# One attention layer and a mixture of experts: value products in batches of eight tiles, the corner tiles added by GpSimd, and experts without transposes

## The diff under test

Heads: the tile of four lower diagonal parts comes first in its group of 17 and not last, has four neighbouring diagonal tiles in it, and goes to a buffer of its own; GpSimd clears its upper parts and adds each 128x128 part into the matching probability tile, so that the products of line 356 go. Value products come for eight tiles at a time, six score tiles later. The maximum's items are spread over 17 score tiles by a list of 0, 1 and 2. Ahead of head 0, 4 items of head 1 are done instead of 12. Set-up: all value rows and the next-key scores come ahead of the first item; the stacking transfers are split between the queues of SyncE and GpSimd. Experts: gate and up products use the weights as the stationary side, 128 columns at a time, so that the hidden tile comes out turned and the transposes go; the expert's weights are copied into a two-slot buffer by ScalarE (gate) and VectorE (up). In the routing some of VectorE's work goes to GpSimd and the gates are made later; in the last sum ScalarE, GpSimd and VectorE each take a part.

```diff
+FIRST_LEAD = 4
 MSLOTS = 4
 SBANKS = 3
-LAG = 4
-FIRST_LAG = 2
-PSLOTS = PER_GROUP
+LAG = 6
+VALUE_KEYS = 2
+PSLOTS = T
+WHOLE = NC * T
...
-        items += [("max", 1, j) for j in range(LEAD, PAIRS)]
+        items += [("max", 1, j) for j in range(LEAD if h else FIRST_LEAD, PAIRS)]
...
+ITEMS_AHEAD = (1, 1, 2, 1, 1, 1, 0, 1, 1, 2, 1, 0, 2, 1, 1, 0, 1)
+DUE = list(itertools.accumulate(ITEMS_AHEAD * NC))
+DUE = [d + (n >= TILES // NC - 1) for n, d in enumerate(DUE)]
...
-                if i == T:
-                    for c in range(NC):
-                        t = TPC * c + g
-                        last = nc.tensor.matmul(bank[:, c * P:(c + 1) * P], k_low[s][0:LOW_ROWS, t * P:(t + 1) * P],
+                if i == 0:
+                    for r in range(TPC):
+                        t = TPC * g + r
+                        last = nc.tensor.matmul(bank[:, r * P:(r + 1) * P], k_low[s][0:LOW_ROWS, t * P:(t + 1) * P],
                                                 q_low[s][0:LOW_ROWS, t * P:(t + 1) * P],
                                                 start=True, stop=True)
                 else:
-                    kb, c = TPC * g + i // NC, i % NC
+                    kb, c = TPC * g + (i - 1) // NC, (i - 1) % NC
...
-            def pe_values(pe, hd, n):
-                s, (g, i) = hd.slot, divmod(n, PER_GROUP)
-                bank, src = pv_ps[0], probs[:, n % PER_GROUP]
-                if n == 0:
+            def pe_values(pe, hd, kb):
+                s, g, r = hd.slot, kb // TPC, kb % TPC
+                if kb == 0:
                     pe.wait_ge(v_ready, hd.h + 1)
                     pe.wait_ge(o_read, hd.h + 1)
-                if i == T:
-                    pe.wait_ge(picked, hd.h * (T + TPC) + (g + 1) * (TPC + 1))
-                    for c in range(NC):
-                        last = nc.tensor.matmul(bank[32 * c:32 * c + 32, g * P:(g + 1) * P],
-                                                v_head[s][:, TPC * c + g, :], src[:, c * P:(c + 1) * P],
-                                                start=False, stop=True, skip_group_check=True)
-                else:
-                    kb, c = TPC * g + i // NC, i % NC
-                    if c == 0:
-                        pe.wait_ge(s_read, hd.h * TILES + (n + NC + NC))
-                        pe.wait_ge(picked, hd.h * (T + TPC) + (g * (TPC + 1) + i // NC + 1))
-                    last = nc.tensor.matmul(bank[32 * c:32 * c + 32, :], v_head[s][:, kb, :], src,
-                                            start=(kb == 0), stop=True, skip_group_check=True)
-                last.then_inc(p_free, 1)
+                pe.wait_ge(s_read, hd.h * TILES + (tile_of(kb, NC - 1) + 1 + NC))
+                pe.wait_ge(picked, hd.h * T + (kb + 1))
+                for c in range(NC):
+                    nc.tensor.matmul(pv_ps[0][32 * c:32 * c + 32, :], v_head[s][:, kb, :], probs[:, (NC * kb + c) % PSLOTS],
+                                     start=(kb == 0), stop=True, skip_group_check=True).then_inc(p_free, 1)
+            def values_at(kb):
+                return tile_of(kb - kb % VALUE_KEYS + VALUE_KEYS - 1, NC - 1) + LAG
+            def tile_of(kb, c):
+                return kb // TPC * PER_GROUP + 1 + NC * (kb % TPC) + c
...
-                                               at * TILES < (n + 1) * (PAIRS + 1)):
+                                               at * (PAIRS + 1) < DUE[n] * max(PAIRS + 1, len(items))):
...
-                    if n == LAG - 1 and hd.h > 0:
-                        pe_last_values(pe, Head(hd.h - 1))
+                    for kb in range(T):
+                        if hd.h > 0 and n == values_at(kb) - TILES:
+                            pe_values(pe, Head(hd.h - 1), kb)
                     if hd.h == NH - 1 and n == NEXT_ADDED_AT:
                         pe_next_values(pe)
-                    if n >= LAG + FIRST_LAG and n - LAG - FIRST_LAG == NC - 1:
-                        for m in range(NC):
-                            pe_values(pe, hd, m)
-                    for g in range(TPC):
-                        for r in range(TPC):
-                            first = g * PER_GROUP + r * NC
-                            end = first + NC + (1 if r == TPC - 1 else 0)
-                            if n == end - 1 + LAG and first > 0:
-                                for m in range(first, end):
-                                    pe_values(pe, hd, m)
+                    for kb in range(T):
+                        if n == values_at(kb):
+                            pe_values(pe, hd, kb)
...
-                    act.wait_ge(p_free, hd.h * TILES + (n + 1))
-                    nc.scalar.activation(probs[:, n % PER_GROUP], score_bank(hd, n)[:], ACT.Exp,
-                                         scale=SCALE).then_inc(s_read, 1)
+                    g, i = divmod(n, PER_GROUP)
+                    group, m = hd.h * NC + g, g * T + i - 1
+                    if i == 0 and group >= 2:
+                        act.wait_ge(picked, (group - 1) * TPC)
+                    if i > 0:
+                        act.wait_ge(p_free, hd.h * WHOLE + (m + 1))
+                    nc.scalar.activation(low_probs[:, group % 2] if i == 0 else probs[:, m % PSLOTS],
+                                         score_bank(hd, n)[:], ACT.Exp, scale=SCALE).then_inc(s_read, 1)
...
+                    group = hd.h * NC + g
+                    low = low_probs[:, group % 2]
                     for i in range(TPC + 1):
-                        n = g * PER_GROUP + (NC * i + g if i < TPC else T)
+                        n = g * PER_GROUP if i == 0 else tile_of(TPC * g + i - 1, g)
                         pool.wait_ge(s_read, hd.h * TILES + (n + NC + 1))
                         pool.sem_inc(tiles_seen, 1)
-                        if i < TPC:
-                            v = probs[:, n % PER_GROUP, i * P:(i + 1) * P]
-                            nc.gpsimd.affine_select(out=v, in_=v, compare_op=ALU.is_ge, fill=0.0, base=-2,
-                                                    pattern=[[-1, P]], channel_multiplier=1).then_inc(picked, 1)
-                        else:
-                            v = probs[:, n % PER_GROUP, :].rearrange("p (t q) -> p t q", q=P)
+                        if i == 0:
+                            v = low.rearrange("p (t q) -> p t q", q=P)
                             nc.gpsimd.affine_select(out=v, in_=v, compare_op=ALU.is_ge, fill=0.0, base=0,
                                                     pattern=[[0, TPC], [1, P]],
-                                                    channel_multiplier=-1).then_inc(picked, 1)
+                                                    channel_multiplier=-1).then_inc(low_picked, 1)
+                        else:
+                            kb = TPC * g + i - 1
+                            v = probs[:, (NC * kb + g) % PSLOTS, (i - 1) * P:i * P]
+                            nc.gpsimd.affine_select(out=v, in_=v, compare_op=ALU.is_ge, fill=0.0, base=-2,
+                                                    pattern=[[-1, P]], channel_multiplier=1).then_inc(up_picked, 1)
+                            pool.wait_ge(low_picked, group + 1)
+                            pool.wait_ge(up_picked, hd.h * T + kb + 1)
+                            nc.gpsimd.tensor_tensor(v, v, low[:, (i - 1) * P:i * P], ALU.add).then_inc(picked, 1)
...
-                stack_keys(sp, Head(0), first_keys)
+                stack_keys(sp, Head(0), WIDE_RUN, first_keys)
                 wait_queries(sp, 2)
-                stack_queries(sp, Head(0), 0, S // 2, first_half)
+                stack_queries(sp, Head(0), WIDE_RUN, 0, S // 2, first_half)
...
+                for c in range(NC):
+                    values(c)
...
+                next_scores()
                 for i, item in enumerate(FIRST_ITEMS):
-                    if i in VALUES_AT:
-                        values(1 + VALUES_AT.index(i))
-                    if i == NEXT_SCORES_AT:
-                        next_scores()
...
+                def keep_values(c):
+                    act.wait_ge(vt_full, c + 1)
+                    nc.scalar.activation(v_nxt[:, cols(c)], pv_ps[0][:], ACT.Copy).then_inc(a_row, 1)
+                    act.wait_ge(row_full, c + 1)
+                    nc.scalar.activation(v_rows[:, TPC * c:TPC * (c + 1)].rearrange("p t c -> p (t c)"), pv_ps[1][:],
+                                         ACT.Copy).then_inc(a_row, 1)
...
+                def times_next_key(c):
+                    pool.wait_ge(q_whole, c + 1)
+                    pool.wait_ge(by_cos, c + 1)
+                    a, b = c * BANK, min((c + 1) * BANK, S - 1)
+                    nc.gpsimd.tensor_tensor(nxt[:, a:b], qu[:, a:b], kf[:, a + 1:b + 1], ALU.mult).then_inc(g_prod, 1)
                 wait_keys(pool)
+                stack_keys(pool, Head(0), OTHER_RUNS, more_keys)
+                wait_queries(pool, 2)
+                stack_queries(pool, Head(0), OTHER_RUNS, 0, S // 2, more_half)
```

(166 more changed lines are left out.)

120 lines of the change are left out of this document (62 added, 58 removed).

## What the kernel has to compute

```python
Q, K, V = x @ Wq, x @ Wk, x @ Wv                  # per head: (2048, 8)
term1 = einsum('bhqd,bhkd->bhqk', Q, K)
term2 = einsum('bhqd,kd->bhqk', Q, r)             # r: sinusoids by position
term3 = einsum('hd,bhkd->bhk', u, K)
term4 = einsum('hd,kd->hk', v, r)
scores = (term1 + term3 + rel_shift(term2 + term4)) / sqrt(8)
x = layernorm(x + softmax(scores) @ V @ Wo + bo)
logits = x @ router_w.T;  topv, topi = top_k(logits, 2);  gates = softmax(topv)
ffn = sum over the 2 experts of gate * ((silu(x @ gw.T) * (x @ uw.T)) @ dw.T)
out = layernorm(x + ffn)
```

## Baseline

| what | us |
|---|---|
| median of 3 runs (lowest to highest) | 1118.02 (1117.55 to 1119.4) |
| the profiled execution: its time, its span | 1117.88, 1116.1 |

### Its profile

The page is one execution under the profiler, slowest core; times in us unless marked ns, Lnnn a source line. Parts: engine busy times, 40 slices in busy tenths (PEclk is TensorE's granted clock), DMA queues, the critical chain, the costliest instruction groups (busy, mean ns, idle before and its releaser), DMA issues. The chain is left out here.

```text
span 1116.1 us, 19897 instructions
## 1 busy us (share of the span) xinstructions
PE 1018.1 (91%) x6818; PEld 438.6 (39%) x6818; DVE 833.5 (75%) x1593; ACT 679.4 (61%) x1325; POOL 219.9 (20%) x463
## 2 busy tenths in 40 slices
PE   6598999999999999999999999999999962999990
PEld 2253434343434334343434344333433231565650
DVE  5679888888888888888888888888884848222325
ACT  6312777777777777777677776777777743333332
POOL 7100111111111111111111111111111100455540
PEclk9776999999999999999999999999999985899995
DMA  8461020202111020202011020202110015111103
GB/s 220 50 199 45 1 54 1 54 3 53 25 30 41 15 54 2 55 2 53 15 41 38 17 55 1 54 2 53 31 39 11 4 62 205 34 39 41 39 31 115
DMA packets 23241, 52.57 MB, mean 47 GB/s; under 512 B 8460, under 2 KB 10892, under 8 KB 22248
## 3 DMA queue, kind: packets, MB, share of 16 engines
q1 hardware_dynamic: 18056, 42.35, 14.0%
q0 software_dynamic: 3936, 7.62, 2.5%
q10 hardware_dynamic: 1152, 1.35, 0.4%
HBM read 35.30 MB, written 12.98 MB: 43 GB/s over the span
## 5 line engine op out<-in xcount | busy, mean ns | idle before, releaser
L499 ACT ACTIVATE probs<-s_ps 128x512 f32<-128x512 f32 x1088 | 571.1, 604 | 249.7 <-PE s_ps L338 144.0
L428 DVE TENSOR_REDUCE red<-mx_ps 128x1 f32<-128x512 f32 x1024 | 634.7, 683 | 110.2 <-PE mx_ps L270 85.4
L365 PE MATMUL pv_ps<-probs,v_head 128*32 128x512 f32 x2048 | 272.8, 605 | 0.2 <-POOL probs L523 0.2
L267 PE MATMUL mx_ps<-k_up,q_up 111*128 111x512 bf16 (+3 forms) x640 | 225.9, 360 | 16.5 <-DMA q_up<-split 15.1
L338 PE MATMUL s_ps<-q_up,k_up 114*128 114x512 bf16 (+3 forms) x640 | 219.3, 349 | 1.3 <-ACT probs L499 1.3
L264 PE MATMUL mx_ps<-k_low,q_low 96*128 96x512 bf16 (+2 forms) x576 | 201.3, 351 | 3.2 <-DVE red L428 2.5
L341 PE MATMUL s_ps<-q_low,k_low 99*128 99x512 bf16 (+3 forms) x576 | 198.0, 346 | 4.1 <-ACT probs L499 2.0
L523 POOL TENSOR_SCALAR_AFFINE_SELECT probs<-probs 128x128 f32<-128x128 f32 x256 | 75.7, 296 | 613.3 <-ACT probs L499 612.1
L264 PEld LDWEIGHTS mx_ps<-k_low,q_low 96*128 96x128 bf16 x576 | 56.3, 98 | 146.9 <-DVE red L428 112.6
L267 PEld LDWEIGHTS mx_ps<-k_up,q_up 111*128 111x128 bf16 x640 | 63.1, 99 | 92.6 <-DVE red L428 48.8
L1439 DVE TENSOR_TENSOR hid<-sg,s_ps 128x512 f32<-128x512 f32 x39 | 26.8, 688 | 84.7 <-PE s_ps L1247 84.7
(11 more groups left out here) (219 smaller groups left out, 730.7 us busy)
## 6 DMA issues: line engine op xcount, KB each, us to landing
o_scratch<-o_head SPq DMA_DIRECT2D x13, 256.0 KB, 3.2
wg<-gate_cols SPq DMA_DIRECT2D x1, 2048.0 KB, 8.1
wu<-up_cols SPq DMA_DIRECT2D x1, 2048.0 KB, 12.5
wd<-down_cols SPq DMA_DIRECT2D x1, 2048.0 KB, 9.3
back<-y_rows SPq DMA_DIRECT2D x4, 512.0 KB, 5.4
q_scratch<-split SPq DMA_DIRECT2D x1, 1536.0 KB, 6.7
r_scratch<-split SPq DMA_DIRECT2D x1, 1536.0 KB, 9.9
k_scratch<-split SPq DMA_DIRECT2D x1, 1536.0 KB, 13.6
```

The lines of the kernel that those rows point to most:

```text
L267: last = nc.tensor.matmul(bank[:, left:BANK], q_up[s][0:UP_MAX_ROWS, t * P:(t + 1) * P], k_up[s][0:UP_MAX_ROWS, k0 + left:k0 + BANK], star ...
L365: last = nc.tensor.matmul(bank[32 * c:32 * c + 32, :], v_head[s][:, kb, :], src, start=(kb == 0), stop=True, skip_group_check=True)
L428: nc.vector.reduce_max(red[:, s, j // NC, j % NC:j % NC + 1], bank, AX.X).then_inc(mx_read, 1)
L499: nc.scalar.activation(probs[:, n % PER_GROUP], score_bank(hd, n)[:], ACT.Exp, scale=SCALE).then_inc(s_read, 1)
```

## Forecast, written ahead of the run

The prediction took TensorE to set the pace in the heads and the experts' loop. It summed 35 us (heads), 10 (expert blocks) and 11 (set-up, routing, last sums) to 56 us saved: 1062 us, range 1042 to 1090.

## On the chip

New time over old: 0.9622, so faster.

The changed kernel takes 1076.01 us (median of 4 runs, 1075.06 to 1076.64) against 1117.94: a ratio of 0.9622, 95% interval 0.9605 to 0.9639. It is 41.9 us faster, about three quarters of the forecast 56 us; the parts of that sum came out quite differently. The profiled execution took 1076.64 us, its span is 1074.9.

What follows compares the result with a forecast made beforehand.

Steps and rivals of the forecast that it cites:

- 35 us in the heads: Heads: net gain of 35 us from dropped corner products and fewer batch starts, after 4 us given back.
- That TensorE sets the pace in both places: Heads and experts' loop: TensorE sets the pace, in the heads busy almost without a gap.
- 25.6 us for the corner products: Heads: taking the small corner products off TensorE saves 0.40 us for each of 64 groups, 25.6 us.
- 13 us for half as many starts of batches: Heads: value products in 128 batches of eight save 128 starts at 0.1 us each, 13 us.
- 4 us given back because VectorE starves: Heads: a batch of 2 us at times starves VectorE, over nine tenths busy; 4 us lost.
- 10 us for the blocks: Expert blocks: dropped transposes (0.60 us) less dearer gate and up products, net 0.25 us counted, 39 blocks, 10 us.
- 11 us from set-up, routing and last sums: Outside heads and blocks: work shared among more engines saves 4, 3 and 4 us, rough estimates from gaps.
- the 4 us that the forecast had for the set-up: Set-up: values ahead and split queues save 4 us, a rough estimate from the stage table's gaps.
- The way to the other side: Heads: 128 batches wait for GpSimd, then starve VectorE, 0.9 us each, 115 us; about 1177 us; slower 0.06.

## Looking back

### Why the prediction was right in its direction and size, and where its steps failed

The kernel went from 1117.94 to 1076.01 us; 1062 (1042 to 1090) had been forecast, from 35 us in the heads, 10 in the experts' blocks and 11 in set-up, routing and last sums. The main cause of the 41.9 us is time taken off TensorE where it sets the pace, in two places about alike: 24.3 us over 39 expert blocks (3.41 to 2.79 us each) and 25.0 us over heads 1 to 14 (50.59 to 48.64 us, but for head 14). The first 157 us of the span lost 6.5 us and the rest 1.6. That the total came so near is partly luck: the blocks gave 14 us more than forecast, which made up for about half of the 29 us that the heads and the rest fell short.

**That TensorE sets the pace in both places: right.** Putting the corner products back on it cost 16.9 us, the transposes 15.4 us and the eight more starts of value batches a head 17.2 us. For corners and transposes a head or block grew by what the timeline shows for them, for the starts by four fifths of it.

**25.6 us for the corner products: too much.** The step took 0.40 us of busy time for each group of corners. That record begins inside the last value product and ends in a change of form that the value batch pays anyway: the batch holds TensorE 1.75 us ahead of corners and 1.86 alone. With the corners put back behind a batch of eight, both together held it 2.08 us: 0.22 us for each of the 64 groups, 0.87 us a head, 14 us for 16 heads.

**13 us for half as many starts of batches: the price of a start was set too low.** The step counted 0.1 us for each, read off records of the maximum's products, which change no form. By the timelines a start costs 0.23 us: two batches of four hold TensorE 0.14 us longer than one of eight (2 x 1.00 against 1.86), and the product ahead of each batch holds it 0.31 us instead of 0.22. Eight starts fewer are 1.85 us a head, 30 us in 16 heads. With batches of four the head took 1.47 us and the kernel 17.2 us more, because some of the price comes back as fewer waits (0.43 us in the head looked at) and head 0 and the stretch behind head 14 got shorter. The Trainium skill, TensorEngine Tiling (Array Packing), Key Properties, says that changing the tiling mode drains TensorE; the trace agrees, at 0.23 us for each batch saved here, where fp32 products of 32 output rows stand between bf16 products of 128.

**4 us given back because VectorE starves: right in sign, too small, and the cause is the placement.** The list of 0, 1 and 2 lets products of the maximum come up before VectorE has freed their slot: six late starts in a head, 0.71 us, where the kernel before has none; in 16 heads that is 11 us. Spreading the items evenly around the same batches leaves two late starts, 0.14 us, and took 0.48 us off each head and 6.8 us off the kernel, 1069.23 us. So four PSUM slots nearly bridge a batch of eight. The sum of a head closes: 0.87 for the corners and 1.85 for the starts, less 0.71, is 2.0 us; 1.95 was measured, and the even spread would have given 2.43.

**10 us for the blocks: the mis-sized term.** The forecast charged gate and up products 0.11 us each for their new form, from records of 1.13 and 1.02 us, and shortened the rest for overlap. From start to start four short fp32 products hold TensorE 0.89 us and one long one 0.86, so the new form was nearly free. With the transposes alone put back a block took 0.44 us more. The other 0.18 us was not tried alone; by the timelines most of it was the turned tile's copy through ScalarE: in the kernel before the down product's weight load starts 0.10 us after the end of that copy in all 39 blocks.

**11 us from set-up, routing and last sums: wrong, they gave nothing.** The step took three rough estimates from gaps and followed no chain of waits. Three mechanisms are in the trace of the changed kernel; a run bears on the first alone.

In the set-up VectorE's sum of two SBUF tiles took 0.69 us before. Now it takes 1.91 and 3.89 us beside GpSimd's products of queries and next keys, and it ends 0.55 us after them (the second case is shown). Then the scores against the next keys hold TensorE 4.4 us ahead of the first maximum (timeline: VectorE, GpSimd, TensorE):

```profile
31.72 3.89 DVE L1005 TENSOR_TENSOR probs<-probs 128x512 f32<-128x512 f32 x1
31.80 3.25 POOL L1049 TENSOR_TENSOR nxt<-probs 128x512 f32<-128x512 f32 x3
...
44.14 4.40 PE L802 MATMUL pv_ps<-of_head_sb,nxt 128*128 128x16 f32 x32 [0.88 <-ACT v_rows L921]
```

The first maximum starts at 48.4 us instead of 40.1 (44.1 to 45.0 in five other traces of runs that change nothing ahead of it; these scores take 3.7 us there). That delay is not what fixed the end: with these scores moved back behind 32 items the first maximum came at 43.0 and head 0 no earlier. What does show in the time is the small constants. They had moved behind the stacking transfers on SyncE's queue, and TensorE waited for them until 77 to 78 us, however early it had come there (waits, 70 to 84 us: total, times, longest; the wait is 6.9 to 7.8 us where the first maximum came at 44.5 to 45.0):

```profile
PE s_ps L809 <- DMA row_col_sb<-row_col: 3.9, 1, 3.9
```

With the products that need them put behind item 60 the kernel took 1072.54 us, 3.5 less, and head 0 started at 96.0 us, 4.6 ahead of the kernel before: about the 4 us that the forecast had for the set-up. Head 0 is longer: it got the eight items that no longer run ahead of it (77 instead of 69), and its weight loads waited for VectorE 26 times; no run tried that alone.

In the routing GpSimd was given 8 of 32 comparisons and one product. It needs 5.19 us for the 8, and TensorE's last product waits for it; VectorE's 24 take 6.39 us, 0.27 each, where 32 took 5.3 before, 0.17 each:

```profile
919.38 6.39 DVE L1479 TENSOR_SCALAR at_col<-count_cols_sb,col_f 128x128 bf16<-128x128 bf16 x24
...
921.68 5.19 POOL L1223 TENSOR_SCALAR at_col<-count_cols_sb,col_f 128x128 bf16<-128x128 bf16 x8
...
926.93 0.25 PE L1267 MATMUL s_ps<-marks,at_col 128*128 128x78 bf16 x1 [0.33 <-POOL at_col L1223]
```

In the last sums GpSimd now sets the pace with 2.5 + 1.26 = 3.8 us a group, against 4.5 on VectorE before. VectorE cannot start until the first group's 3.8 us are over, so what the later groups save is spent in front:

```profile
1052.34 2.35 POOL L1240 TENSOR_SCALAR back<-back,gate 128x128 f32<-128x128 f32 x4 [5.85 <-DMA back<-y_rows]
1054.78 1.26 POOL L1243 TENSOR_TENSOR x<-x,back 128x512 f32<-128x512 f32 x1
1056.02 2.53 POOL L1240 TENSOR_SCALAR back<-back,gate 128x128 f32<-128x128 f32 x4
1056.14 0.78 DVE L1541 TENSOR_TENSOR y<-x,back 128x512 f32<-128x512 f32 x1 [10.89 <-POOL x L1243]
```

**The way to the other side, that each batch waits for GpSimd and then starves VectorE, 0.9 us each time: the first half did not happen, the second cost a tenth of that.** GpSimd's select and add take 0.30 and 0.46 us, and the value products come six score tiles later; TensorE waited 1.1 us for them in the whole run. The late starts of 0.71 us a head are 0.09 us for each of its eight batches.

What stays open: why VectorE's comparisons beside GpSimd's are slower, and how much of the set-up's loss is the lower granted clock (0.56 of full speed between the first maximum and head 0, against 0.73 in the kernel before); neither was tried alone.

### What to carry to other kernels

On a saturated engine, price an instruction by the distance from its start to the next start, with and without it, and not by its record: here 0.40 us of record was 0.22 us of time, and a form that looked 0.11 us dearer was 0.03 dearer. Batch products whose form differs from their neighbours', and spread the other work evenly until a trace shows a reason not to. Work given to an idle engine helps where it has slack before its result is needed, as in the heads; where it joins a short serial chain, as in the routing and the last sums, the slower engine becomes the chain.

### What the runs showed of the hardware

A VectorE sum of two SBUF tiles stood still while GpSimd multiplied two SBUF tiles (0.69 us alone; 3.89 us beside three GpSimd products of 3.25 us in all), and reductions that read PSUM did not (682 ns beside GpSimd's adds, 684 before). The Trainium skill, SBUF — State Buffer, Who interferes with whom, says that VectorE instructions with two SBUF inputs contend with GpSimd instructions that read SBUF and that `tensor_reduce` never does on trn2; the trace agrees on the first, and on the second for reductions that read PSUM.

The same 16 small fp32 products took 4.40 us right behind the products for the value rows, where the granted clock was 0.83 over the stretch, and 6.84 us behind 32 maxima, where it was 0.50, the level of 1.2 GHz. In four other runs, with the same products in the same place, the clock was 1.00, the level of 2.4 GHz, and they took 3.72 us.
